# Target attention on eight cores: scores of groups 0, 3 and 4 in one piece, and no visit to a later block of TensorE's code

## What was changed

Groups 0 to 6 had their scores in two pieces. The groups 0, 3, 4 (number modulo 4 equal to 0 or 3) now have them in one, each product over 384 columns in place of one over 256 and one over 128. In the source that is 16 products fewer in the code of groups 0 and 4, which they share, and 16 fewer in that of group 3: 32 products, 128 instructions. The visit is taken out as well: TensorE, before the loop, jumped to a block in the middle of the loop's code (within group 2's part) and straight back.

```diff
     def pieces(u):
+        if u < WHOLE and u % LOOPED in (0, LOOPED - 1):
+            return [(0, T)]
         return [(0, 8), (8, T)] if u < WHOLE else [(0, 6)] if u == A1 else [(6, 11), (11, T)]
...
-            visited = pe.alloc_register("visited")
-
-            def visit(name):
-
-                nc.br(f"{name}_pad", engines=[mybir.EngineType.PE])
-                nc.switch_bb(f"{name}_home")
-
-            def pad(name):
-                nc.br(f"{name}_past", engines=[mybir.EngineType.PE])
-                with nc.body(f"{name}_pad", valid_engines=[mybir.EngineType.PE]):
-                    pe.reg_mov(visited, 1)
-                    nc.br(f"{name}_home", engines=[mybir.EngineType.PE])
-                nc.switch_bb(f"{name}_past")
-
...
-            visit("third_group")
             nc.tensor.transpose(ps_trans[:, 2 * P:3 * P], wo, ident[:]).then_inc(woT_ready, 1)
...
                     scores(u, 0)
                     if u == 2:
                         weighted(u - 1, 0)
-                    scores(u, 1)
+                    if u > 0:
+                        scores(u, 1)
...
                     if u == 2:
                         transpose_ctx(u - 2)
-                        pad("third_group")
                         weighted(u - 1, 1)
                 with pe.If_eq(turn, 0):
                     scores(LOOPED - 1, 0)
-                    scores(LOOPED - 1, 1)
                     weighted(LOOPED - 2, 0)
```

## The program it belongs to

```python
q = target_item @ W_q.T                  # (2048, 128), 4 heads of 32
k = history_sequence @ W_k.T             # (2048, 200, 128)
v = history_sequence @ W_v.T
scores = jnp.einsum('bhd,bhld->bhl', q, k) / SCALE
scores = jnp.where(mask != 0, scores, -inf)
attn = jax.nn.softmax(scores, axis=-1)
out = jnp.einsum('bhl,bhld->bhd', attn, v).reshape(B, 128)
return out @ W_o.T
```

## Baseline

| what | value |
|---|---|
| time, median of 3 (range) | 104.28 us (103.39 to 104.66) |
| profiled execution | 103.86 us; span of its slowest core 102.3 us |
| spans of the 8 cores | 100.5 to 102.3 us |
| TensorE products, busy | 75.2 us (74%) in 1528 instructions |
| TensorE weight loads, busy | 52.1 us (51%) in 1528 instructions |
| VectorE busy | 74.2 us (73%) |
| ScalarE, GpSimd busy | 42.6 us, 28.6 us |
| hist queue | 26.95 MB, 80.7% of the 16 DMA engines' time |
| instruction queues | 11 packets, 0.18 MB (q8); 4 packets, 0.03 MB (q14) |
| chain that ended last | PE 40%, DMA 32%, issue 13%, DVE 7% |

### Profiler output for the unedited kernel

The page is one execution under the profiler, slowest core; times in us unless marked ns, Lnnn a source line. Parts: engine busy times, 40 slices in busy tenths (PEclk is TensorE's granted clock), DMA queues, the critical chain, the costliest instruction groups (busy, mean ns, idle before and its releaser), DMA issues.

```text
span 102.3 us, 3782 instructions; the slowest of 8 cores (100.5 to 102.3 us)
## 1 busy us (share of the span) xinstructions
PE 75.2 (74%) x1528; PEld 52.1 (51%) x1528; DVE 74.2 (73%) x86; ACT 42.6 (42%) x152; POOL 28.6 (28%) x91
## 2 busy tenths in 40 slices
PE   0159305994089989892794299999899999899951
PEld 0133002463036967760392283785586986788740
DVE  3805895858899498994999777099999999906410
ACT  2240043962192159025902536025528226776421
POOL 4701997000170043004300430005307005362100
PEclk9999999999755999999999755999999999999999
DMA  0999999999999999999999999999989993000000
GB/s 10 279 247 301 318 317 298 330 338 329 321 332 348 343 362 321 338 337 327 341 326 319 344 343 350 314 349 327 332 302 369 330 289 125 6 26 6 6 0 26
DMA packets 5487, 27.16 MB, mean 266 GB/s; under 512 B 608, under 2 KB 992, under 8 KB 3552
## 3 DMA queue, kind: packets, MB, share of 16 engines
q1 hardware_dynamic: 5472, 26.95, 80.7%
HBM read 26.81 MB, written 0.13 MB: 264 GB/s over the span
## 4 chain that ended last, share of the span: by engine, by line
PE 40%; DMA 32%; issue 13%; DVE 7%; POOL 2%; ACT 2%; SPq 1%; DVEq 0%; ACTq 0%; POOLq 0%
DMA x<-hist 29%; PE ps_ctx L571 14%; PE ps_scores L536 11%; DVE xT L295 6%; DMA x<-consts 4%; PE ps_scores L544 3%; POOL weights L207 2%; PE ps_y L629 2%; PE ps_ctx L578 2%; PE ps_scores L629 2%; PE ps_trans L592 1%; DVE probsT L308 1%; PE ps_ctx L599 1%; SPq L230 1%; PE ps_scores L525 1%
## 5 line engine op out<-in xcount | busy, mean ns | idle before, releaser
L295 DVE STREAM_TRANSPOSE xT<-x 128x1024 f32<-128x1024 f32 (+5 forms) x34 | 57.7, 1724 | 10.4 <-DMA x<-hist 10.4
L207 POOL COPY weights<-probsT 32x104 f32<-32x104 f32 (+2 forms) x69 | 17.9, 260 | 59.8 <-DVE probsT L308 47.0
L536 PE MATMUL ps_scores<-xT,keys 128*32 128x128 f32 (+4 forms) x544 | 29.7, 369 | 3.4 <-DVE xT L295 2.0
L571 PE MATMUL ps_ctx<-x,weights 128*32 128x128 f32 x768 | 25.8, 283 | 4.4 <-issue 4.0
L536 PEld LDWEIGHTS ps_scores<-xT,keys 128*32 128x32 f32 x544 | 18.0, 126 | 14.4 <-issue 11.8
L571 PEld LDWEIGHTS ps_ctx<-x,weights 128*32 128x32 f32 x768 | 21.5, 113 | 6.5 <-issue 5.4
L207 ACT COPY weights<-probsT 32x104 f32<-32x104 f32 (+2 forms) x69 | 18.5, 268 | 12.5 <-DVE probsT L308 9.8
L413 ACT ACTIVATE probs<-ps_scores,negmax 128x416 f32<-128x416 f32 (+2 forms) x9 | 5.1, 571 | 24.3 <-DVE negmax L299 24.3
L299 DVE TENSOR_REDUCE negmax<-ps_scores 128x1 f32<-128x417 f32 (+2 forms) x9 | 4.8, 531 | 8.6 <-PE ps_scores L544 8.6
L453 ACT COPY keys<-x 32x128 f32<-32x128 f32 x16 | 4.8, 301 | 6.7 <-DVE x L319 6.5
L525 PE MATMUL ps_scores<-masked,picks 128*128 128x416 bf16 (+2 forms) x9 | 3.4, 381 | 5.1 <-issue 5.1
(11 more groups left out here) (59 smaller groups left out, 45.8 us busy)
## 6 DMA issues: line engine op xcount, KB each, us to landing
x<-hist SPq DMA_DIRECT2D x10, 1024.0 KB, 16.2
x<-hist SPq DMA_DIRECT2D x15, 512.0 KB, 11.1
x<-hist SPq DMA_DIRECT2D x5, 1152.0 KB, 19.3
x<-hist SPq DMA_DIRECT2D x2, 640.0 KB, 19.4
x<-consts SPq DMA_DIRECT2D x1, 384.0 KB, 3.6
x<-hist SPq DMA_DIRECT2D x1, 384.0 KB, 13.5
x<-hist SPq DMA_DIRECT2D x1, 256.0 KB, 13.2
mask_in<-mask SPq DMA_DIRECT2D x1, 200.0 KB, 7.6
```

Source lines behind the costliest of these rows:

```text
L207: last = engine_copy(weights[g % 2][QUAD * a:QUAD * (a + 1), t0:t1, tile, a, :], probsT[g % 2][QUAD * tile:QUAD * (tile + 1), t0:t1, a, :])
L295: nc.vector.transpose(xT[g % 2][:, c0:c1], x[k][:, c0:c1]).then_inc(xT_ready, 1)
L536: last = nc.tensor.matmul(ps_scores[u % 2][QUAD * tile:QUAD * (tile + 1), first:first + (full - s0) * QUAD], keys[:, b, n0 + tile].rearran ...
L571: op = nc.tensor.matmul(ctx_bank(u)[QUAD * tile:QUAD * (tile + 1), :], held[:, t, tile].rearrange("p a m -> p (a m)"), x[g % XBUFS][:, at: ...
```

## Expected

The prediction took VectorE, waiting for group 4's scores and then hardly idle, to bound the kernel. Those scores end 1.8 to 2.4 us earlier, carried to the end: 104.3 - 2.1 = 102.2 us, range 100.9 to 105.0.

## Measured

The kernel now needs 4.6% more time.

The changed kernel takes 109.42 us (107.88 to 109.93), the kernel before 104.47 us on the same chip (103.39 to 105.13): ratio 1.046, 95% interval 1.029 to 1.063. It is slower by 4.6%. Ratios here are taken from executions in which neither half of the cores was slowed as a whole, so they can differ a little from the ratio of the two medians. The profiled execution took 109.46 us.

A forecast was written before the change was run, and what follows sets the result against it.

The forecast's parts named there:

- the 3.54 us gap: In group 2's weighted sums, first turn: TensorE waits 3.54 us for late code; with 128 fewer instructions the turn ends before it.
- the price of group 3's scores: Group 3's scores in one piece start at 51.1 us and take at most 3.2 us plus 0.6, where 1.7 was left.
- 2.1 us given back: Added time for group 3's one-piece scores, set against savings of 3.5 and 1.3 us; weighted sums then end near 59.0.
- group 4's columns at 60.3 us: Group 4's scores wait for VectorE until 60.3 us, take 3.2 to 3.8 plus 0.6, and end at 64.1 to 64.7.
- data do not hold it: Around group 4's scores: hist transfers are issued ahead and thin out by then, so data do not hold VectorE; no size.
- group 0's later scores as harmless: Group 0's scores wait until 20.0 us for all columns; with transfers queued far ahead, this should not tell at the end.
- The strongest other way: Without the visit TensorE stops 3 to 4 us around group 2's scores, late code hits group 6: 106.3 us; no separate chance.

## Looking back

### Why the prediction was wrong

The prediction was 102.2 us, faster by 2%; measured were 109.42 us against 104.47, slower by 4.6% (2.9% to 6.3%), outside its range of 100.9 to 105.0.

**The main cause.** TensorE makes the scores of groups 3 and 4, now in one piece each, wholly or mostly at half clock, and the rest of the kernel waits for them: 5.32 us and 4.36 us on the slowest core, where the same products take 2.79 us at full clock. With TensorE's waiting time filled by four extra products, which add nothing to the result, all eight cores made both at 2.79 us, and the kernel took 1.011 times the time of before (1.007 to 1.015) instead of 1.046. In the profiled execution of the changed kernel one core kept its clock in both pieces and was done in 102.0 us, the others in 104.9 to 107.9. With 64 instructions that are never run put behind group 0's code, four cores kept their clock in group 4's scores alone and were done in 104.4 to 105.3 us, the other four in 107.1 to 108.5. The rest, about 1%, is a late group 2 and the waiting itself; the removed visit alone costs 0.8% (0.3% to 1.4%) with the scores in two pieces, and keeping it in the changed kernel takes back nothing that stands clear of the noise (1.042, 1.035 to 1.050).

**Right: the 3.54 us gap goes.** In the kernel before TensorE stood still for 3.54 us in the weighted sums of group 2. The prediction read this as code that arrives late, ahead of a border of a 16 KB piece, with the first turn ending before it once it holds 128 instructions fewer. The gap is gone in the changed kernel. That it is late code, the kernel before's own trace shows: on its slowest core a packet of 16 KB of code starts at 56.11 us, and TensorE goes on at 58.28; in all kernels it went on from such gaps 2.2 to 3.2 us after a packet started. In other versions it moves with the instructions ahead of it: two matrix instructions later (each has a weight load beside it) with some four instructions fewer, 35 later with about 70 fewer. The Trainium skill (Runtime: NRT & Kernel Launch, "Instruction fetch mechanics") states that code comes in blocks of 16 KiB, 256 instructions, and that the next is fetched while one runs. The packets of 16 KB in the trace agree, and so does one that started at 31.87 us, while TensorE was at work, and left no gap. The section also calls the cost of crossing such a border "mostly hidden"; here a crossing cost up to 3.54 us, and 4.3 us of standing still ended with such a packet ahead of group 1; the measurement decides.

**Wrong: the price of group 3's scores.** The prediction's sum had at most 3 x 1.08 = 3.2 us for them, a price taken at full clock, and 2.1 us given back, so that the weighted sums of group 2, which follow, end at 59.0 us; they ended at 63.9. For group 4's scores it had 3.2 to 3.8 us; they took 4.36. Ahead of group 3's scores TensorE finds nothing to do until the last columns are transposed: it waits 3.72 us, and then takes 5.32. In the kernel before the two pieces also wait there, but the first piece, about 2.5 us of work, sits in the middle of the wait and leaves less behind it. The granted clock of 54 to 60 us is 0.53, close to the lower of the two levels, 1.2 GHz. The Trainium skill (TensorE: Matmul & The Clock Gate, Part 1) says of the clock that "the default state is throttled, and activity releases the throttle"; the filled version agrees, where added activity alone brought 2.79 us back.

**Wrong: group 4's columns at 60.3 us.** The prediction let group 4's scores start when VectorE has transposed their last columns, and took 60.3 us for that from the trace of before, as if TensorE had no part in it. It has: VectorE takes the maximum of group 3 first, and only then transposes the last two of group 4's three loads. So the two engines take turns: maximum, remaining columns, scores in one piece, maximum. One round from maximum to maximum is 6.1 us of VectorE (60.49 to 66.64, when the scores start) and 5.1 us of TensorE at half clock, 11.2 us in all (60.49 to 71.71); with the clock kept it is 9.6 us. With two pieces in group 4 and group 3 alone in one, the columns were ready in time: group 3's scores ran wholly or mostly at half clock on all eight cores (4.5 to 5.6 us), group 4's maximum came 8.4 us behind group 3's, all but 1.0 us of group 3's 3.6 us delay was made good there (medians of the cores), and the kernel cost nothing (ratio 1.002). The prediction's "data do not hold it" was too strong as well, though it didn't decide the outcome: in the kernel before two transpositions of VectorE there waited 0.53 and 0.68 us for a history load, and the chain that ended last ran from 61.77 to 68.44 us through a load that had waited for group 2's weighted sums.

**Not foreseen: group 2 is late.** Its maximum comes at 48.0 us instead of 43.8 (medians of the cores). This hangs on the part that groups 0 and 4 share: it appears whenever group 0 is in one piece, with the visit or without it (48.0 to 49.0), and never when group 0 is in two (43.8 to 44.7). The prediction had group 0's later scores as harmless because transfers are queued ahead; transfers were, TensorE's own code was not. Group 0's scores end 2.1 us later, the packet of code needed next starts at 29.4 us instead of 25.8 (medians of the cores), and the two behind it at 36.9 and 44.3 instead of 32.2 and 39.2. On the slowest core these left gaps of 2.70 and 2.18 us, together the delay of group 2 there (48.50 us against 43.68). A version in which the code lay where it lay before moved the gap (to 6.08 us ahead of group 1's scores on one core), but its packets started as late (30.2, 36.6, 44.0), and it left group 2 at 48.6 and the time at 1.040. Why the first packet starts about 4 us later, when group 0's scores end only 2.1 us later, isn't shown. The late group 2 costs little while the clock is kept: it was as late in the filled kernel (48.4), which lost 1.1% in all. At half clock it may be more, and no run has groups 3 and 4 in one piece with group 2 on time. An estimate: with group 3 alone in one piece and group 2 on time, group 3's maximum stood at 57.0 us, in the changed kernel at 59.6, so up to 2.6 us of the changed kernel's delay of 6.4 at group 4 can hang on the late group 2.

**Which group costs.** Groups 0 and 4 in one piece with group 3 in two: 1.027 (1.017 to 1.037). Group 4's scores ran at half clock there too (4.44 us on the slowest core; one core kept its clock, at 2.79 us, and was done in 103.2 us, the others in 104.2 to 107.0). They came this time behind gaps of 2.57 us (at a border of the code) and 1.34 us (at the end of the turn), not behind a wait for columns. So half clock followed idle time of TensorE of either kind, and it cost time where all else waited for the whole piece behind it.

**The strongest other way** named in the prediction, that code fetched late without the visit would stop TensorE around group 2's scores and behind the loop (106.3 us), had the right side, for a wrong reason: stops around group 2's scores came, but with the visit kept they were there too, and late code behind the loop was 0.44 us. The visit brought two packets of code in early, at 12.2 and 18.9 us, and none of the later ones came sooner for it.

### What to carry to other kernels

A product that is merged to save instructions is priced at the clock it will run at: if it waits for all its data, the engine stands idle first, and the merged work may run at half speed. Before merging pieces, follow the ring of waits: here the transposition of a group's last columns stood behind the maximum of the group before, so the first piece was what let TensorE work in the meantime. Times of other engines in a trace are no fixed points; ask for each what it waited for, and whether the change moves that.

### What the runs showed of the hardware

Work added to fill a wait made a kernel faster: 4 products of 512 columns, about 4 us of TensorE, took the ratio from 1.046 to 1.011.

The length of the wait alone didn't decide the clock: in the changed kernel, on core 1 a wait of 2.42 us was followed by 2.79 us at full clock, on core 4 of the same execution one of 2.21 us by 4.24 us, and 3.72 or 3.73 us by 4.48 to 5.35 us on the cores that had it.

Code doesn't arrive as fast as it is run. Gaps without releaser in the first turn stood at points about 256 instructions apart by count (28.50, 41.46, 48.59 and 58.28 us on the slowest core of the kernel before, with one point between the first two that left no gap), while hist transfers kept the DMA engines at nine tenths. The packets of 16 KB that bring the code took about 1 us each and started 6.0 to 9.9 us apart (25.86, 31.87, 39.19, 46.18 and 56.11 us); TensorE went on 2.2 to 2.6 us after the start of the one that it had stopped for. In the second turn, over the same code, there was neither a gap at these points nor a packet between 62.36 and 89.06 us.

A jump to a later block of code and back, made long before the code was needed, brought two more packets and spared none: the instruction queue moved 11 with it and 9 without, and the packets of the first turn started at 25.8 to 62.1 us with it and 26.1 to 63.7 without.
